# Routing the second mixture inside the attention heads, with rows scattered to expert slots

**Profile.** How to read it: one execution, slowest core, us unless ns; L and a number is a source line. 1 busy time by engine, 2 the same in 40 slices (tenths; PEclk the granted TensorE clock), 3 DMA queues, 4 the chain that set the end, 5 groups by cost and what they waited for, 6 DMA issues and landing times. The chain is left out here.

```text
span 906.0 us, 16213 instructions
## 1 busy us (share of the span) xinstructions
PE 674.2 (74%) x3982; PEld 491.9 (54%) x3982; DVE 596.9 (66%) x1759; ACT 396.8 (44%) x1210; POOL 329.2 (36%) x371
## 2 busy tenths in 40 slices
PE   4889997658888888504789888888556897888830
PEld 2355666547777777403544444444445776777720
DVE  4576765576665656275578999999466565566528
ACT  2545443323233333303269999999241333233320
POOL 2001010025777777600322122200003677777740
PEclk9999998758998999956969999999775899899985
DMA  9999100024687763294900000000003587774347
GB/s 304 306 361 343 47 1 1 4 94 136 213 244 230 239 197 103 96 371 138 307 21 1 2 1 1 0 1 1 1 24 96 166 247 232 233 236 148 105 173 308
DMA packets 126257, 129.88 MB, mean 143 GB/s; under 512 B 11199, under 2 KB 115681, under 8 KB 124162
## 3 DMA queue, kind: packets, MB, share of 16 engines
q1 hardware_dynamic: 113922, 93.35, 32.6%
q0 software_dynamic: 12288, 35.99, 12.3%
HBM read 93.85 MB, written 37.22 MB: 145 GB/s over the span
## 5 line engine op out<-in xcount | busy, mean ns | idle before, releaser
L837 POOL DMA_INDIRECT moe_xg<-xn_rows,moe_row x128 | 137.7, 1076 | 129.6 <-issue 121.5
L854 POOL DMA_INDIRECT plane_rows<-moe_y,moe_add_row x128 | 132.1, 1032 | 62.7 <-issue 31.6
L926 PE MATMUL moe_bank<-all_ring,moe_xgT 128*128 (+1 forms) x512 | 153.4, 426 | 0.0
L1008 ACT ACTIVATE moe_act_g<-moe_bank 128x128 f32<-128x128 f32 x128 | 35.5, 278 | 224.4 <-PE moe_bank L926 224.4
L1497 ACT ACTIVATE diff_prob<-diff_p_s,diff_neg_max 128x256 f32<-128x256 f32 x256 | 118.5, 493 | 1.3 <-DVE diff_neg_max L1596 1.3
L926 PEld LDWEIGHTS moe_bank<-all_ring,moe_xgT 128*128 128x128 f32 x512 | 97.7, 212 | 8.5
L916 PE MATMUL moe_bank<-all_cf,moe_xg 128*128 128x128 f32 x256 | 55.7, 303 | 52.2 <-DMA moe_xg<-xn_rows,moe_row 52.1
L906 PEld LDWEIGHTS moe_bank<-moe_cols_now,moe_hot 128*128 128x128 bf16 x1024 | 79.9, 161 | 18.8 <-DVE moe_cols_now L1094 13.4
L906 PE MATMUL moe_bank<-moe_cols_now,moe_hot 128*128 128x3 bf16 x1024 | 78.1, 198 | 15.6 <-DVE moe_cols_now L1094 15.6
L1090 DVE TENSOR_TENSOR moe_hot<-all_cb,moe_pos 128x1024 bf16<-128x1024 bf16 x128 | 87.7, 685 | 0.6
L941 PE MATMUL moe_bank<-all_ring,moe_hT 128*128 (+1 forms) x256 | 80.2, 396 | 1.5 <-ACT moe_hT L1014 1.5
(11 more groups left out here) (223 smaller groups left out, 1169.7 us busy)
## 6 DMA issues: line engine op xcount, KB each, us to landing
all_ring<-in_L_ffn_w_gate_dram SPq DMA_DIRECT2D x128, 128.0 KB
all_ring<-in_L_ffn_w_up_dram SPq DMA_DIRECT2D x128, 128.0 KB
all_ring<-in_L_ffn_w_down_dram SPq DMA_DIRECT2D x32, 512.0 KB
plane_rows<-all_zero SPq DMA_DIRECT2D x16, 1024.0 KB, 10.8
moe_ranks<-plane_rows SPq DMA_DIRECT2D x16, 1024.0 KB, 7.1
xn_rows<-moe_xn SPq DMA_DIRECT2D x8, 320.0 KB, 2.3
moe_xg<-xn_rows,moe_row POOLq DMA_INDIRECT x128, 4.9
plane_rows<-moe_y,moe_add_row POOLq DMA_INDIRECT x128
```

The source lines that it names most:

```text
L837: pool.indirect_dma_start(xg[k][:, :], None, table[:, :], bass.IndirectOffsetOnAxis(ap=row[k // FIN][:, k % FIN:k % FIN + 1], axis=0), bou ...
L854: pool.indirect_dma_start(planes[:, :], bass.IndirectOffsetOnAxis(ap=add_row[k // FIN][:, k % FIN:k % FIN + 1], axis=0), y[k % NY][:, :], ...
L926: last = pe.matmul(p_gu[k % 2][:, 0:2 * F], xgT[k % 2][:, c, :], g.ring[:, ds(slot, 1), c * 2 * F:(c + 1) * 2 * F].rearrange("p e f -> p ( ...
```

**Old kernel.**

- median of 3 runs: 901.45 us (900.07 to 912.21)
- profiled execution: 908.01 us, span 906.0 us
- TensorE busy: 674.2 us (74%)
- VectorE busy: 596.9 us (66%)
- ScalarE busy: 396.8 us (44%)
- GpSimd busy: 329.2 us (36%)
- DMA, software queue (indirect): 12288 packets, 35.99 MB
- DMA, hardware queue: 113922 packets, 93.35 MB

**Task.**

```python
x = x + gla(layernorm(x)); x = x + moe(layernorm(x))
x = x + diff_attention(layernorm(x)); x = x + moe(layernorm(x))

def moe(x):                        # T = 1024 tokens, E = 64 experts, K = 8, C = 128 slots an expert
    probs = softmax(x2 @ gate_w.T)
    top_w, top_i = top_k(probs, K)
    pos = place of the token in its expert's list, in the order of the tokens
    valid = pos < C                # what comes after the 128th token of an expert is dropped
    xg[expert, pos] = x2[token]    # [E, C, 256], zero where no token is
    h = silu(xg @ w_gate) * (xg @ w_up);  y = h @ w_down      # F = 128
    out[token] += y[expert, pos] * top_w

def diff_attention(x):             # 16 heads of two softmax maps each, per batch of 256 tokens
    attn = (p1 - lam * p2) @ v
    attn = attn * rsqrt(mean(attn ** 2, -1) + EPS) * gamma * (1 - LAMBDA_INIT)
    return attn.reshape(b, t, 256) @ Wo.T
```

**Patch.** The routing of a batch (root, projection, residual, norm, logits, choice, places) is done while the heads of the next batch run, and a batch later its tokens are scattered: each token's row, with its 64 weights, its 8 sorted keys and its number (329 floats), goes to up to eight slots of a zeroed table of 64 x 128 rows, in 16 indirect DMAs per batch. The roots are made without ScalarE, from a shifted guess and three Newton steps. The expert loop reads two experts' slots by one plain DMA on SyncE's queue, four pairs ahead; the table of one-hots and the gather are gone, and the place of a result follows from the row's own keys. The loops over batches and experts are unrolled in both parts. In the first mixture the zeroing of the gathered tiles moves behind the exponentials.

```diff
+def placed_mixture(nc, g, tag, planes, out):
+        xg = [m.sb(f"xg{k}", [P, FIN, SLOT_ROW]) for k in range(XPAIRS)]      # XPAIRS 4, FIN 2, SLOT_ROW 329
...
+            def _(sp):
+                def load_rows(i):
+                    if i >= XPAIRS:
+                        sp.wait_ge(s.y_ready, FIN * (i - XPAIRS) + FIN)
+                        sp.wait_ge(s.plane_ready, i - XPAIRS + 1)
+                    sp.dma_start(xg[i % XPAIRS][:, :, :], g.slot_rows[i * FIN * CAP:(i + 1) * FIN * CAP, :]
+                                 .rearrange("(j p) w -> p j w", p=P)).then_inc(loaded[i % XPAIRS], 16)
+                for i in range(XPAIRS):
+                    load_rows(i)
...
+                for q in range(ring, NE // LOAD):                             # ring 6, LOAD 4
+                    sp.wait_ge(s.y_proj, (q - ring + 1) * LOAD)
+                    load_experts(sp, g, q * LOAD, q % ring * LOAD, g.ring_loaded[q % ring])
+                    g.ring_uses[q % ring] += 1
+                    for i in range(LOAD // FIN):
+                        load_rows(XPAIRS + (q - ring) * LOAD // FIN + i)
+                    if q >= ring + 2:
+                        landed(q - 2)
...
+            def _(pool):
+                for e in range(NE):
+                    pool.wait_ge(s.y_ready, e + 1)
+                    pool.indirect_dma_start(planes[:, :], ... plane[e // FIN % 4][:, e % FIN:e % FIN + 1] ..., y[e % NY][:, :], ...)
...
+            def _(pe):
+                for e in range(NE):
+                    gate_up(e)
+                    if e >= 2:
+                        down(e - 2)
+                    if e + TURN_LEAD < NE:
+                        turn_x(e + TURN_LEAD)                                 # waits for loaded; TURN_LEAD 2
+                    if e >= 1:
+                        turn_h(e - 1)
...
+            def _(dve):
+                def places_of(i):
+                    dve.tensor_tensor(above[i % 2][:, :, :], now[:, :, KEYS:TOKEN], mine[...], ALU.is_gt)
+                    dve.tensor_reduce(count[i % 2][:, :], above[i % 2][:, :, :], AX_X, ALU.add)
+                    dve.scalar_tensor_tensor(plane[i % 4][:, :], now[:, :, TOKEN], float(TOPK * TOK), count[i % 2][:, :],
+                                             ALU.add, ALU.add).then_inc(s.plane_ready, 1)
...
 def differential_attention(nc, g, w):
 # SyncE
+                for q in range(TABLE_PARTS):
+                    ... sp.dma_start(table[:, some, first:last], g.zero ...).then_inc(s.table_zeroed, 16)
 # GpSimd
+                def place_rows(b, i):
+                    t, r = divmod(i, TOPK)
+                    ...
+                    pool.indirect_dma_start(g.slot_rows[:, :], bass.IndirectOffsetOnAxis(ap=slot[b % 2][:, t, r:r + 1], axis=0),
+                                            rows[b % 2][:, t, :], None, bounds_check=SLOTS - 1, oob_is_err=False)
+                for b in range(BATCH):
                     steps(b)          # with batch b - 2's 16 place_rows at SCATTERS = {2: 1, 8: 2, 9: 2, ... 15: 2}
                 for t in range(2):
                     weigh_outputs(BATCH - 1, t)
+                for k in range(2 * TOPK):
+                    place_rows(BATCH - 2, k)
+                number_tokens(BATCH - 1)
+                for k in range(2 * TOPK):
+                    place_rows(BATCH - 1, k)
 # TensorE, within the heads h of batch b
+                            if h == 9:
+                                turn_o(b - 1)
+                            if h == 10:
+                                project_o(b - 1)
+                            if h == 13:
+                                turn_x(b - 1)
+                            if h == 14:
+                                logits_of(b - 1)
 # VectorE, within the heads h of batch b
+                            if h == 0:
+                                keys_of(b - 2)
+                            if h == 1:
+                                weights_of(b - 2)
...
+                            if h == 4:
+                                sums_of(b - 1)
+                            if h == 8:
+                                norm_outputs(b - 1)
+                            if h == 10:
+                                add_outputs(b - 1)
+                            if h == 11:
+                                norm_of(b - 1)
+                            if h == 12:
+                                rows_of(b - 1)
+                            if h == 15:
+                                choose(b - 1)
...
                 keep_inverses(BATCH - 1)
+                keys_of(BATCH - 2)
+                weights_of(BATCH - 2)
                 outputs_of(BATCH - 1)
                 sums_of(BATCH - 1)
+                norm_outputs(BATCH - 1)
+                add_outputs(BATCH - 1)
+                norm_of(BATCH - 1)
+                rows_of(BATCH - 1)
+                choose(BATCH - 1)
+                keys_of(BATCH - 1)
+                weights_of(BATCH - 1)
```

More of the change, by code:

```diff
@@ L38 @@
 ROW = D + NE
+SLOTS = NE * CAP
+KEYS, TOKEN = D + NE, D + NE + TOPK
+SLOT_ROW = TOKEN + 1
 PLANE_ROWS = TOPK * TOK
@@ L58 @@
 HI_MASK = -8192
+ROOT_SEED = float(0x5f3759df)
 class Part:
@@ L1002, in _ @@
                 exps_of(NT // 2 - 1)
+                for k in range(STEP):
+                    act.activation(xg[k][:, 0:D], g.zero[:, :], ACT.Copy).then_inc(s.xg_zeroed, 1)
+                    act.activation(xg[k][:, D:ROW], g.zero[:, 0:NE], ACT.Copy).then_inc(s.xg_zeroed, 1)
                 def silu(e, k):
@@ L1263, in _ @@
                 sp.dma_start(gamma[:, :], w.b_gamma.partition_broadcast(P)).then_inc(s.small_loaded, 16)
+                sp.dma_start(gw[:, :], g.gate_w).then_inc(s.gw_loaded, 16)
+                sp.dma_start(consts[:, :], w.cf[:, CF:CF_MINE]).then_inc(s.consts_loaded, 16)
                 load_first_experts(sp, g)
+                table = g.slot_rows[:, :].rearrange("(p r) w -> p r w", p=P)
+                for q in range(TABLE_PARTS):
+                    some = slice(q * SLOTS // P // TABLE_PARTS, (q + 1) * SLOTS // P // TABLE_PARTS)
+                    for first, last in ((0, D), (D, SLOT_ROW)):
+                        sp.dma_start(table[:, some, first:last], g.zero[:, 0:last - first].unsqueeze(1)
+                                     .to_broadcast([P, some.stop - some.start, last - first])).then_inc(s.table_zeroed, 16)
             @block.gpsimd
@@ L1300, in steps @@
                     for h in range(AH):
[L1301 to L1310, removed]
+                        i = h - PIECES_FROM
+                        if 0 <= i < NG and b < BATCH - 1 or h in (BACK, BACK + 1) and b > 0:
+                            pool.wait_ge(s.mix_ready, AH * b + h + 1)
+                        if 0 <= i < NG and b < BATCH - 1:
+                            for t in range(2):
+                                split_lower(b + 1, i // 2, t, i % 2)
+                        if b > 0:
+                            if h in (BACK, BACK + 1):
+                                weigh_outputs(b - 1, h - BACK)
+                            if BACK + 2 <= h < BACK + 2 + NEWTON:
+                                root_of_squares(b - 1, h - BACK - 2)
+                            if h == AH - 1:
+                                number_tokens(b - 1)
+                        if b > 1:
+                            first = sum(SCATTERS.get(k, 0) for k in range(h))
+                            for k in range(first, first + SCATTERS.get(h, 0)):
+                                place_rows(b - 2, k)
                 pool.memset(v_pad[:, :, :, :, :], 0.0).then_inc(s.v_zero, 1)
@@ L1316, in _ @@
                 pool.wait_ge(s.v_ready, NT)
-                steps(0, first=True)
-                with pool.Fori(1, BATCH - 1) as b:
+                for b in range(BATCH):
                     steps(b)
-                steps(BATCH - 1, last=True)
                 for t in range(2):
                     weigh_outputs(BATCH - 1, t)
+                for k in range(2 * TOPK):
[3 more added lines that the diff above has]
+                    place_rows(BATCH - 1, k)
+                for k in range(2):
+                    pool.wait_ge(rows_placed[k], 16 * 2 * TOPK * BATCH // 2)
             @block.tensor
@@ L1336, in _ @@
                     last.then_inc(s.w_turned, 1)
+                pe.wait_ge(s.gw_loaded, 16)
+                pe.wait_ge(s.wT_ready, 1)
+                for k in range(KD):
+                    last = pe.transpose(banks[0][:, k * NE:(k + 1) * NE], gw[:, k * P:(k + 1) * P], ident[0:NE, 0:NE])
+                last.then_inc(s.gw_turned, 1)
                 vs = [p_o, p_w]
                 def split_turn(b, group, into):
-                    if isinstance(b, int) and b == 0:
+                    if b == 0:
                         pe.wait_ge(s.split_ready, 2)
+                        if group >= 2:
+                            pe.wait_ge(s.splitT_ready, group - 1)
                     else:
@@ L1403, in values_of @@
```

(134 more changed lines are left out.)

409 lines of the change are left out of this document (345 added, 64 removed).

**Estimate beforehand.** It took VectorE and ScalarE as full in the heads, and row loads queued behind weights as limiting the second expert loop. 901.5 + 23 + 5 - 2.5 - 13 gave about 914 us, range 893 to 934.

**Outcome.** The edit cost 9.1% of the run time.

| | before | after |
|---|---|---|
| median | 901.77 us (900.07 to 912.21, 4 runs) | 988.67 us (985.79 to 991.33, 4 runs) |
| ratio after/before | | 1.0914, 95% interval 1.0865 to 1.0963 |
| profiled execution, span | 908.01 us, 906.0 us | 991.33 us, 989.1 us |

The kernel became 9% slower. The ratio and its interval are those on record; the quotient of the two medians of the table is 1.096. These are lines of the timeline of the kernel after, which answer to the earlier trace rows: the last head, an indirect DMA of the new scatters, the first gate/up matmul of the second mixture, and the last result.

The account below looks back on a forecast made before the run.

Parts of the forecast that it names:

- the queue puts the rows behind the weights, with no lead: Second expert loop: row loads stand behind nine weight loads whose issue takes 4.6 us, landing after about 8.5 us.
- the size of a round: Second expert loop: each of ten rounds takes 8.5 us until rows land plus 4 us of steps, 12.5 against 11.4.
- expert's step of 1.35 us: Second expert loop: steps without a wait, the other 24 experts, take 1.35 us each.
- forecast to give back 13 us: Second expert loop as a whole: 163 us instead of 176, so -13 us.
- +23 us: Attention heads: VectorE and ScalarE full; some 10 us more VectorE work per batch, less 2 of slack, for three batches.
- between last head and first gate/up: Last head to second mixture's first gate/up matmul: chain 33, scatters 21, landing, barrier and load 8; 62 to 64, +5 us.
- 2.5 us back from the zeroing moved in the first mixture: First mixture: moving the zeroing saves 2.5 us.
- The opposite way that was named: Rows land by 7 us, half the added VectorE work fits: loop 146, heads +10, kernel 882 to 886 us.

**Why the prediction was wrong.**

The kernel became slower mainly because the row loads of the second expert loop stand behind the weight loads on one queue: the loop takes 217.3 us like this and 140.6 with the order exchanged, against 176.4 in the kernel before. The heads, 35.6 us longer over three batches, are the second cause.

**Right: the queue puts the rows behind the weights, with no lead.** It was said that two row loads stand behind nine weight loads, that these start when expert 4q+3 is projected, and that expert 4q+8 is turned one step later. So it is: in each of ten rounds TensorE idles for about 8.9 us on a row load. With only the order exchanged, rows ahead of weights, the loop fell from 217.3 to 140.6 us and the kernel from 988.67 to 909.96 us; with the rows on ScalarE's queue loop and kernel took 130.3 and 900.25 us. The Trainium skill, page "DMA: Bandwidth & Descriptors", section "Queues, rings and completion order", says that on each DMA engine descriptors are consumed in ring order. The traces agree, with 5.75 us from the rows' issue to their use behind whole weight loads, and 3.5 where the weight loads had been cut to 8 of 128 partitions. The same page of the Trainium skill, section "Issuing engines are not separate DMA queues", says that DMAs started by several engines run on the same 16 DMA engines. This too is seen, since with the rows on ScalarE's queue the DMA engines were busy for the whole of the rounds at 321 GB/s and the rows landed after 4.9 us.

**Failed: the size of a round, "12.5 against 11.4 now".** It took 17.5 us, and as the loop has ten rounds, this is 50 of the 71 us by which the sum was short (the spans of the two profiled executions differ by 83, and 12.5 were forecast). Two terms were too small. Until the rows are used 10.5 us pass, not 8.5: 4.7 for the issue of the weights, then 5.75. And the steps up to the next round take 6.7 us, not 4. For the expert's step of 1.35 us the prediction gave no row. With its transposes an expert costs TensorE 1.62 us, the distance between the gate/up matmuls (L1324) of two experts where nothing is waited for. The end of the loop of the kernel before, where no one-hots are left to turn, already has this 1.62, with the transposes of rows (L916) between two experts, and 1.41 without them:

```profile
864.38 1.03 PE L926 MATMUL moe_bank<-all_ring,moe_xgT 128*128 128x256 f32 x4
...
865.78 0.38 PE L916 MATMUL moe_bank<-all_cf,moe_xg 128*128 128x128 f32 x2
866.00 1.03 PE L926 MATMUL moe_bank<-all_ring,moe_xgT 128*128 128x256 f32 x4
...
867.41 1.03 PE L926 MATMUL moe_bank<-all_ring,moe_xgT 128*128 128x256 f32 x4
```

Besides, the first step behind each idle stretch takes 2.9 us: its four gate/up matmuls take 1.91 us instead of 1.03, at a granted clock of 1.2 GHz. Over the nine rounds the mean clock was 0.76. The Trainium skill, page "TensorE: Matmul & The Clock Gate", section "HAM oscillation — how this bites in real kernels", tells of a loop whose waits for DMA leave the engine at the low clock each time. The trace agrees: behind each of the ten idle stretches of 8.6 to 9.5 us the four matmuls took 1.91 us. The other 24 experts at 1.62 instead of 1.35 us make 6 us more. The forecast's sum was also off in itself: ten rounds of 12.5 us and 24 experts at 1.35 are 157 us, not 163. So the loop, forecast to give back 13 us, cost 40.9.

**Failed: the heads, "+23 us", which left out TensorE's clock.** The reason was that VectorE and ScalarE are full, and that about 10 us per batch come to VectorE, of which 2 find room. Measured are 7.0, 9.7 and 9.5 us more on VectorE, 26.3 in all and near what was said, and +9.9, +9.9 and +15.8 us of time, 35.6 in all. On top of VectorE's work come stretches at 1.2 GHz. Batches 1 to 3 ran without a break at 2.4 GHz before; now their mean granted clocks are 0.91, 0.97 and 0.79 of that. In each batch TensorE, in its program order, waits some 3 us for rows that VectorE has not made, and a stretch at 1.2 GHz follows. Without the norm's 12 small operations these waits are 0.5 to 0.7 us and the granted clocks 1.00, 1.00 and 0.96. The first two lines are of the kernel after, the third is the first batch without the operations:

```profile
548.79 1.11 PE L1783 MATMUL diff_p_w<-all_cf,diff_rows 128*128 128x128 f32 x4 [2.89 <-DVE diff_rows L2099]
605.48 0.66 PE L1783 MATMUL diff_p_w<-all_cf,diff_rows 128*128 128x128 f32 x4 [3.13 <-DVE diff_rows L2099]
546.81 0.66 PE L1783 MATMUL diff_p_w<-all_cf,diff_rows 128*128 128x128 f32 x4 [0.52 <-DVE diff_rows L2097]
```

Leaving the operations out took 6.7 us from VectorE in the three batches and 18 us from their time, 146 instead of 164. Against the kernel before, these shorter heads have 19.5 us more on VectorE and take 17.7 us more, so at a nearly full clock 1.8 us found room, not the 6 that were forecast. An estimate from these numbers: of the 35.6 us some 24.5 are VectorE's work (26.3 less 1.8), close to the forecast 23, and some 11 are the waits and the low clock, which the prediction did not have. The effect is not proportional: doubling the operations added only 5 us to the three batches, 0.2, 5.5 and -0.4.

In one execution with the same heads the third batch took 50.9 instead of 55.8 us, at clock 0.97 instead of 0.79, so about 5 us of that batch are the clock. Why it fell in the middle of the third batch stays open. The same wait of 1.01 us precedes that point in the execution that stayed at 2.4 GHz.

**Nearly right: between last head and first gate/up.** It was said: 33 us of chain, 21 of scatters, 8 for landing, barrier and first load, in place of 58 us (59.6 between the two starts in the trace). The chain takes 32.8 us (670.91 to 703.70) and the scatters 20.1. The rest takes 14.5: the scatters end at 723.84, the first row load is issued at 731.64, and then VectorE waits not for rows, which TensorE turns at 734.66, but for the small table of slot numbers, issued behind the row loads. The timeline shows the last three:

```profile
731.64 1.90 SPq L1254 DMA_DIRECT2D moe_xg<-slot_rows  x4
...
733.58 0.47 SPq L1259 DMA_DIRECT2D moe_mine<-in_cf_dram  x1
...
737.84 0.76 DVE L1393 TENSOR_SCALAR moe_xgT<-moe_bank 128x256 f32<-128x256 f32 x2 [34.98 <-DMA moe_mine<-in_cf_dram]
```

**Not seen: 2.5 us back from the zeroing moved in the first mixture.** The heads began 0.9 us later than before, not earlier.

**The opposite way that was named,** rows that do not queue and half of VectorE's added work absorbed, came about in neither half. Its time of 882 to 886 us was met only by a kernel with the rows on their own queue and the weights' bytes left out as well (882.56 us), while the heads kept their full cost. Of its two halves the first could be had by order alone: with the rows ahead of the weights they were used 3.2 us after the round's wait, and the loop, at 140.6 us, was shorter than the 146 named.

**What to carry to other kernels.**

When a transfer moves onto a queue that another stream uses, its latency is the issue time and the bytes of all that is put in front of it in the same round; compare this with the lead in steps of the consumer, and issue what is needed first, first. Here the exchange of two lines was worth 79 us of 989. Engines that are nearly full give little room for overlapped work: here 26 us more on VectorE came with 36 us of time, of which an estimated 11 come from waits that VectorE caused on TensorE in program order and from the clock. How much of an added us shows is not constant, so look at where in the program order the other engine waits. Take the length of a step from a stretch in which the step is whole and the engine in question sets the pace.

**What the hardware did that was not expected.**

- A load's issue on SyncE depends on its size: four gate loads took 1.91 us with 128 partitions and 1.33 with 8, the load of the down weights 0.48 and 0.31 us.
- TensorE stayed at 1.2 GHz although busy for 5.00 of 5 us in three windows in a row, here in the third batch of heads of the kernel after:

```profile
630.00:635.00 5.00, 3.35 (x20) 1.90 (x17) 4.72 (x14) 3.55 (x15) 2.62 (x10) 0.85 0.02 5
635.00:640.00 5.00, 5.00 (x19) 2.34 (x18) 4.22 (x8) 3.77 (x15) 3.60 (x8) 0.50 0.12 44
640.00:645.00 5.00, 5.00 (x18) 2.29 (x17) 3.79 (x10) 3.16 (x13) 3.78 (x5) 0.50 0.35 126
645.00:650.00 5.00, 5.00 (x19) 2.64 (x17) 3.31 (x7) 2.91 (x10) 3.78 (x5) 0.50 0.37 135
```

  A wait of TensorE of 1.01 us, for the mix that VectorE makes, stands ahead of it and ends at 633.52 us. With rows ahead of weights the same wait, in the same heads, was followed by no low stretch; without the Newton steps and with twice as many a low stretch of about 3.5 us followed it.

- With two queues filled, the DMA engines kept 321 GB/s over 77.5 us of weight rows of 512 bytes and 1 KB, slot rows of 1316 bytes and scatters of 1 KB; the loop of the kernel before moved 257 GB/s over the 20 us from 730 us.
